# Head-wise attention in groups of four key tiles, with paired query blocks and maxima laid out by DMA

### Which function is being tuned?

```python
def _mha(x, kv, Wq, Wk, Wv, mask, causal):
    m = mask[:, None]
    Q = jnp.einsum('bsd,hdk->bhsk', x, Wq) * m
    K = jnp.einsum('bsd,hdk->bhsk', kv, Wk) * m
    V = jnp.einsum('bsd,hdk->bhsk', kv, Wv) * m
    energy = jnp.einsum('bhsk,bhtk->bhst', Q, K)
    lengths = jnp.sum(energy[:, :, 0, :] != 0, axis=-1)
    energy = jnp.where(cols[None, None, None, :] >= lengths[:, :, None, None], -jnp.inf, energy)
    if causal:
        energy = jnp.where(cols[None, :] > cols[:, None], -jnp.inf, energy)
    score = jax.nn.softmax(energy / jnp.sqrt(dk), axis=-1)
    return jnp.einsum('bhst,bhtk->bhsk', score, V) * m

z = _mha(x, x, Wq1, Wk1, Wv1, mask0, causal=True)
x1 = _layernorm(x + z, ln1_g, ln1_b)
z = _mha(x1, context, Wq2, Wk2, Wv2, mask1, causal=False)
x2 = _layernorm(x1 + z, ln2_g, ln2_b)
z = jnp.maximum(x2 @ fc1_w.T + fc1_b, 0.0) * mask0
x = _layernorm(x2 + (z @ fc2_w.T + fc2_b) * mask0, ln3_g, ln3_b)
scores = jnp.einsum('brd,bfd->brf', x, ctx)
out = x + jnp.einsum('brf,bfd->brd', jax.nn.softmax(scores, axis=-1), ctx)
```

### What was edited?

A head becomes two halves of four key tiles. In the causal stage the tiles are taken in the order 0, 7, 1, 6, 2, 5, 3, 4, and quarter r of TensorE holds query blocks r and 7 - r in place of r and r + 4; the output goes out in five DMAs per group of heads there. Value matmuls stand at the end of a half. The maxima are 8 columns, turned by one transpose into a maximum buffer; ScalarE and VectorE write their high and low parts to two small tiles, and two DMAs put each of those as one row into the query stack, so the 16 rows of maxima and the constant that spread them are gone. The constant, `minus` and `shift_hi` go, and the exponential scores have 98 rows in place of 113.

```diff
-M_ROWS = 1 + 2 * NC
-K_EXP = 3 * DK + M_ROWS
+K_EXP = K_MAX + 2
...
+    TILES = (0, 7, 1, 6, 2, 5, 3, 4) if causal else tuple(range(NC))
+    POS = {i: p for p, i in enumerate(TILES)}
+    HALVES = 2
+    T = NC // HALVES
     HEADS = GROUPS * HPG
     RING = 4
...
+    PAIRS = (0, 3, 1, 2)
+    READY = 3
...
+        def slot(n, j):
+
+            return SLOTS * n + POS[j]
+
+        def turn_slot(n):
+
+            return SLOTS * n + NC
+
+        Z_DMAS = 5 if causal else 1
...
+            def max_rows(n):
+
+                sp.wait_ge(row_hi_done, n + 1)
+                sp.dma_start(f32(qst[n % RING][K_MAX:K_MAX + 1, :]), f32(row_hi[n % 2][:, :])).then_inc(row_in[n % 2], 16)
+                sp.wait_ge(mx_read, turn_slot(n) + 1)
+                sp.dma_start(f32(qst[n % RING][K_MAX + 1:K_EXP, :]), f32(row_lo[n % 2][:, :])).then_inc(row_in[n % 2], 16)
...
+            max_rows(0)
             for n in range(HEADS):
                 if n + 2 < HEADS:
                     load(n + 2)
+                if n + 1 < HEADS:
+                    max_rows(n + 1)
...
-                m = NC * n + j
-                if j == 0:
+                m = slot(n, j)
+                if POS[j] == 0:
                     pe.wait_ge(qk_in[n % RING], 7 * 16 * (n // RING + 1))
-                wait(pe, red_done, m - 1)
+                wait(pe, mx_read, m - 1)
                 for h, a, z in query_tile_blocks(j):
                     last = pe.matmul(mx[m % 2][:, a:z], qst[n % RING][0:K_MAX, j * P:(j + 1) * P],
...
             def turn_max(n):
 
-                pe.wait_ge(red_done, NC * (n + 1))
-                pe.wait_ge(shift_hi_done, n + 1)
-                wait(pe, z_done, n - 1)
-                rows = acc[n % 2][:, 0:P]
-                pe.matmul(rows, shift[n % 2][:, :], ident[:, :], is_transpose=True, start=True, stop=False)
-                pe.matmul(rows, shift_hi[:, :], minus[:, :], start=False, stop=True).then_inc(shift_turned, 1)
-
-            def exp_tile(n, i):
-
-                if i == 0:
-                    pe.wait_ge(qrow_done, n + 1)
+                m = turn_slot(n)
+                pe.wait_ge(mx_read, m)
+                pe.transpose(mx[m % 2][0:NC, 0:P], shift[n % 2][:, :], ident[:, :]).then_inc(mx_done, 1)
+
+            def exp_tile(n, p):
+
+                i = TILES[p]
+                if p == 0:
+                    pe.wait_ge(row_in[n % 2], 32 * (n // 2 + 1))
                 for x, (h, a, z) in enumerate(key_tile_blocks(i)):
-                    k = e_before[i] + x
+                    k = e_before[p] + x
...
             def quarters(n, at, lhs, weights, present, start):
 
 
-                by_quarter = weights[:, :].rearrange("p (a r s) -> p r a s", a=2, s=P)
+                blocks = weights[:, :].rearrange("p (j s) -> p j s", s=P)
                 last = None
                 for r in range(HPG):
-                    halves = [a for a in range(2) if present(HPG * a + r)]
+                    j = query_blocks(r)
+                    halves = [a for a in range(2) if present(j[a])]
                     if not halves:
                         continue
-                    lo, hi = halves[0], halves[-1] + 1
-                    dst = acc[n % 2][r * DK:(r + 1) * DK, at + lo * P:at + hi * P].rearrange("p (a s) -> p a s", s=P)
-                    last = pe.matmul(dst, lhs, by_quarter[:, r, lo:hi, :], start=start, stop=False,
+                    lo, hi = halves[0], halves[-1]
+                    dst = acc[n % 2][r * DK:(r + 1) * DK, at + lo * P:at + (hi + 1) * P].rearrange("p (a s) -> p a s", s=P)
+                    last = pe.matmul(dst, lhs, blocks[:, j[lo]:j[hi] + 1:j[1] - j[0], :], start=start, stop=False,
                                      tile_position=(0, r * DK), skip_group_check=True)
                 return last
...
+            def values(n, h):
+
+                if h == 0:
                     pe.wait_ge(v_in[n % RING], 16 * (n // RING + 1))
-                pe.wait_ge(exp_done, NE * n + e_before[2 * k + 2])
+                    wait(pe, z_done, n - 1)
+                pe.wait_ge(exp_done, NE * n + e_before[T * (h + 1)])
                 if causal:
-                    pe.wait_ge(cut_done, NC * n + 2 * k + 2)
-                for i in (2 * k, 2 * k + 1):
-                    last = quarters(n, 0, vst[n % RING][:, i * DK:(i + 1) * DK], pt[n % 2][i], from_tile(i), i == 0)
-                if causal:
-                    if k:
-                        last = pair_sum(n, k - 1)
-                    if k == UNITS - 1:
-                        last = pair_sum(n, k)
-                elif k == UNITS - 1:
-                    sums(n, pt[n % 2][NC - 2], from_tile(0))
-                    sums(n, pt[n % 2][NC - 1], from_tile(0))
-                    pe.wait_ge(sum_done, CHAIN * (n + 1))
-                    last = sums(n, chain[n % 2], from_tile(0))
+                    pe.wait_ge(cut_done, NC * n + T * (h + 1))
+                if h:
+                    if causal:
+                        pair_sum(n, 0)
+                        pair_sum(n, 1)
+                    else:
+                        sums(n, pt[n % 2][NC - 2], from_tile(0))
+                        sums(n, pt[n % 2][NC - 1], from_tile(0))
+                for p in range(T * h, T * (h + 1)):
+                    i = TILES[p]
+                    last = quarters(n, 0, vst[n % RING][:, i * DK:(i + 1) * DK], pt[n % 2][i], from_tile(i), p == 0)
+                if h:
+                    if causal:
+                        pair_sum(n, 2)
+                        last = pair_sum(n, 3)
+                    else:
+                        pe.wait_ge(sum_done, CHAIN * (n + 1))
+                        last = sums(n, chain[n % 2], from_tile(0))
                 last.then_inc(av_done, 1)
...
-            def unit(n, k):
-                ahead, j0, j1 = MAX_AHEAD[k]
-                exp_tile(n, 2 * k)
-                if n + ahead < HEADS:
-                    max_tile(n + ahead, j0)
-                    max_tile(n + ahead, j1)
-                if k == TURN_ACC_UNIT and n:
-                    turn_acc(n - 1)
-                exp_tile(n, 2 * k + 1)
-                if k == TURN_UNIT and n + 1 < HEADS:
-                    turn_max(n + 1)
-                if k:
-                    values(n, k - 1)
-                elif n:
-                    values(n - 1, UNITS - 1)
+            def first_half(n):
+                for x in range(T):
+                    exp_tile(n, x)
+                    if n + 1 < HEADS:
+                        max_tile(n + 1, TILES[T + x])
+                if n:
+                    values(n - 1, 1)
+
+            def second_half(n):
+                for x in range(T):
+                    exp_tile(n, T + x)
+                    if x == 0 and n + 1 < HEADS:
+                        turn_max(n + 1)
+                    if x == T - 1 and n:
+                        turn_acc(n - 1)
+                    if n + 2 < HEADS:
+                        max_tile(n + 2, TILES[x])
+                values(n, 0)
 
             pe.wait_ge(ready, READY)
-            for j in range(NC):
+            for j in TILES:
                 max_tile(0, j)
             turn_max(0)
-            for j in range(NC // 2):
+            for j in TILES[:T]:
                 max_tile(1, j)
             for n in range(HEADS):
-                for k in range(UNITS):
-                    unit(n, k)
-            values(HEADS - 1, UNITS - 1)
+                first_half(n)
+                second_half(n)
+            values(HEADS - 1, 1)
...
-            def exps(n, i):
-                if i == 0:
-                    wait(act, av_done, UNITS * (n - 1))
+            def exps(n, p):
+                i = TILES[p]
+                if p == 0:
+                    wait(act, av_done, HALVES * (n - 1))
                 for x, (h, a, z) in enumerate(key_tile_blocks(i)):
-                    k = e_before[i] + x
+                    k = e_before[p] + x
...
-            def shift_parts(n):
-                act.wait_ge(red_done, NC * (n + 1))
-                wait(act, shift_turned, n)
-                act.activation(shift_hi[:, 1:M_ROWS].rearrange("p (t c) -> p t c", t=2),
-                               shift[n % 2][:, 1 + NC:M_ROWS].unsqueeze(1).broadcast_to([P, 2, NC]), ACT.Copy)                   .then_inc(shift_hi_done, 1)
+            def max_row_hi(n):
+                m = turn_slot(n)
+                act.wait_ge(mx_done, m + 1)
+                wait(act, row_in[n % 2], 32 * (n // 2))
+                act.activation(row_hi[n % 2][:, :], mx[m % 2][0:NC, 0:P], ACT.Copy).then_inc(row_hi_done, 1)
...
-                for i in range(NC):
-                    exps(n, i)
-                    if i == 1 and n:
+                for p in range(NC):
+                    exps(n, p)
+                    if p == T and n:
                         copy_acc(n - 1)
-                    if i == SPLIT_TILE and n + 1 < HEADS:
-                        shift_parts(n + 1)
```

(120 more changed lines are left out.)

24 lines of the change are left out of this document (9 added, 15 removed).

### Where does the old version spend its time?

The page is one execution under the profiler, slowest core; times in us unless marked ns, Lnnn a source line. Parts: engine busy times, 40 slices in busy tenths (PEclk is TensorE's granted clock), DMA queues, the critical chain, the costliest instruction groups (busy, mean ns, idle before and its releaser), DMA issues. The chain is left out here.

```text
span 3259.1 us, 54153 instructions
## 1 busy us (share of the span) xinstructions
PE 2871.9 (88%) x20864; PEld 2055.0 (63%) x20864; DVE 1989.7 (61%) x3213; ACT 1384.2 (42%) x2817; POOL 1440.7 (44%) x1292
## 2 busy tenths in 40 slices
PE   7997899999999114999799999999999589699999
PEld 6886666666666113788466666666665477587777
DVE  5342666666666445543477777777776688534443
ACT  1221455555555342111166666666666244222222
POOL 0000566666666331000188888888888455200000
PEclk9999899999999556999799999999999799899999
DMA  6554333333332998654322323223231432222210
GB/s 247 182 212 154 89 90 91 105 94 95 93 87 71 181 180 203 219 201 183 103 70 64 89 69 82 72 68 82 64 82 42 140 103 91 91 94 93 91 39 33
DMA packets 239203, 361.80 MB, mean 111 GB/s; under 512 B 28066, under 2 KB 142882, under 8 KB 238948
## 3 DMA queue, kind: packets, MB, share of 16 engines
q1 hardware_dynamic: 238948, 358.34, 37.5%
HBM read 223.49 MB, written 134.76 MB: 110 GB/s over the span
## 5 line engine op out<-in xcount | busy, mean ns | idle before, releaser
L695 DVE TENSOR_REDUCE cross_shift<-cross_mx 128x1 f32<-128x1024 f32 x512 | 603.2, 1220 | 200.0 <-PE cross_mx L505 198.0
L618 ACT ACTIVATE cross_weights<-cross_et 128x512 f32<-128x512 f32 x1024 | 555.7, 595 | 228.1 <-PE cross_et L525 227.4
L664 POOL TENSOR_TENSOR cross_chain<-cross_chain,cross_weights 128x1024 f32<-128x1024 f32 x256 | 612.9, 2394 | 76.5 <-ACT cross_weights L618 48.8
L691 DVE CUSTOM_DVE_ANT_0 self_mx<-self_mx,self_tri 128x128 f32<-128x128 f32 (+7 forms) x512 | 381.6, 776 | 199.1 <-PE self_mx L505 199.1
L618 ACT ACTIVATE self_weights<-self_et 128x512 f32<-128x512 f32 (+3 forms) x768 | 361.9, 490 | 305.6 <-PE self_et L525 293.4
L525 PE MATMUL cross_et<-cross_q_stack,cross_k_stack 113*128 113x512 f32 x1024 | 370.0, 441 | 2.8 <-ACT cross_weights L618 2.8
L656 POOL TENSOR_TENSOR self_pair<-self_weights 128x896 f32<-128x896 f32 (+3 forms) x256 | 327.8, 1281 | 66.5 <-ACT self_weights L618 45.2
L505 PE MATMUL cross_mx<-cross_k_stack,cross_q_stack 97*128 97x512 f32 x1024 | 285.6, 401 | 22.1 <-DMA cross_k_stack<-len_mask 20.4
L525 PE MATMUL self_et<-self_q_stack,self_k_stack 113*128 113x512 f32 (+3 forms) x768 | 277.7, 403 | 3.4 <-ACT self_weights L618 0.7
L539 PE MATMUL cross_acc<-cross_weights,cross_v 128*32 128x256 f32 x4096 | 273.9, 385 | 0.0
L525 PEld LDWEIGHTS cross_et<-cross_q_stack,cross_k_stack 113*128 113x128 f32 x1024 | 168.0, 188 | 165.0 <-ACT cross_weights L618 104.8
(11 more groups left out here) (194 smaller groups left out, 5140.2 us busy)
## 6 DMA issues: line engine op xcount, KB each, us to landing
self_k_stack<-k_split SPq DMA_DIRECT2D x192, 128.0 KB
self_q_stack<-q_split SPq DMA_DIRECT2D x192, 128.0 KB
cross_k_stack<-k_split SPq DMA_DIRECT2D x192, 128.0 KB
cross_q_stack<-q_split SPq DMA_DIRECT2D x192, 128.0 KB
proj_raw<-in_xt SPq DMA_DIRECT2D x16, 1024.0 KB, 8.2
v_heads<-proj_v_batch SPq DMA_DIRECT2D x8, 2048.0 KB, 7.7
q_split<-proj_stage0hi SPq DMA_DIRECT2D x16, 512.0 KB, 3.9
q_split<-proj_stage0lo SPq DMA_DIRECT2D x16, 512.0 KB, 4.8
```

Of the source, the lines that this page charges most:

```text
L618: act.activation(pt[n % 2][i][:, a:z], et[k % E_BANKS][:, 0:z - a], ACT.Exp, scale=SCALE)\
L664: pool.tensor_tensor(chain[n % 2][:, :], so_far[:, :], pt[n % 2][i][:, :], ALU.add).then_inc(sum_done, 1)
L691: dve.tensor_tensor_reduce(out=scores, in0=scores, in1=tri_sb[:, S - end:S], scale=-1.0, scalar=3e38, op0=ALU.add, op1=ALU.min, accum_out= ...
L695: dve.tensor_reduce(out, mx[m % 2][:, :], AX.X, ALU.max, negate=True).then_inc(red_done, 1)
```

### What were the times without the change?

| | us |
|---|---|
| median of 3 runs | 3262.28 |
| lowest, highest | 3260.21, 3273.18 |
| the profiled execution | 3260.82, with a span of 3259.1 |
| PE busy | 2871.9 (88%) |
| DVE busy | 1989.7 (61%) |
| POOL busy | 1440.7 (44%) |
| ACT busy | 1384.2 (42%) |

### What happened to the run time?

The edit cost 10.3% of the run time.

| | before | after |
|---|---|---|
| median of 4 runs, us | 3263.77 | 3603.78 |
| lowest, highest | 3260.21, 3273.18 | 3589.57, 3610.85 |
| ratio to the kernel before | 1 | 1.1031 (95% interval 1.099 to 1.1073) |
| profiled execution and its span | 3260.82, 3259.1 | 3610.85, 3608.8 |
| PE, DVE, ACT, POOL busy | 2871.9, 1989.7, 1384.2, 1440.7 | 3041.6, 1885.9, 1367.9, 1442.3 |

A forecast was written before the change was run, and what follows sets the result against it. TensorE was taken as the bound, with added in-order waiting: plus 1.8 us a cross head and 1.5 a self head, together 64 x 3.3 = 210 us, for 3,470 us, range 3,360 to 3,570.

The forecast's parts named there:

- The direction: Whole kernel: slower by over 0.5%, at chance 0.88.
- the first wait: Second half of a cross head: turned maxima read at 3.4 us, subtracted at 3.7; TensorE idles near 2, half about 6.7.
- The first step that failed: Half of four cross tiles: about 4.4 us, the 8 evictions end to end, where TensorE has 3.5 us of work.
- The second step that failed: Self attention: the same sum with narrower tiles gives about 12.7 us a head, plus 1.5.
- The savings: Each head: two transposing matmuls and the 17-row multiply removed, switches halved, for 0.5 us of TensorE time.
- The rival: Turned maxima: short stall as ScalarE runs ahead, 0.5 us back on 128 heads, 3,200 us; faster by over 0.5% 0.08.
- The row DMAs: Row copies of the maxima by DMA: several us to land, so they stay off the path.

### Why the prediction had the direction and one wait right, and the size too low

The main cause of the outcome: TensorE serves one program in order, and the change put two things into it that wait for buffers while nothing else can go ahead. First, once a head the turned maxima stay in one of the two maximum buffers until ScalarE, which has four exponentials and a copy before them, reads them; moving ScalarE's read forward, and nothing else, took the kernel from 3603.8 to 3400.0 us. Second, exponential and maximum tiles now alternate, where two maximum tiles used to stand between two exponential tiles; that alone, put into the kernel before by moving one line, cost 129 us (3409.9 beside 3281.1 us). With both undone and the value matmuls back in groups of two key tiles, but row DMAs, tile order, paired query blocks and the turn in a maximum buffer kept, the kernel took 3282.4 us beside 3281.1.

**The direction and the first wait were right.** The forecast said that ScalarE would read the turned maxima 3.4 us into the second half and VectorE would subtract at 3.7 us. The trace has 2.9 and 3.2 us (a half beginning at 2308.34, reads at 2311.28 and 2311.56), and the half takes 7.02 us where 6.7 was forecast. "TensorE idles near 2 us" measured 1.38 us, with further time inside the matmuls around it. The Trainium skill (Perfetto Trace Analysis, section "Identifying Performance Opportunities") says that the same gap repeating on the engine that should be saturated can mean too little SBUF or PSUM for the next tile; this trace agrees, with the gap of up to 1.4 us seen 57 times in a cross window of 990 us, and the buffer was short because its reader came late, as moving the read showed.

**The first step that failed is the cost of a group of four tiles.** The forecast put a half of four cross tiles at 4.4 us, ScalarE's eight exponentials end to end, and gave as the reason that four key tiles stand in a row. Measured, the half takes 5.03 us, and the runs show another reason: the order of exponential and maximum tiles. In alternation, two tiles took 2.58 us also with value matmuls behind every second tile, and with both maximum tiles between the two exponential tiles 2.10 us. Nor are the exponentials end to end: the eight of them (four pairs of 1.08 us) span 4.66 us, with about 0.1 us between pairs in which ScalarE waits for TensorE. They begin 0.60 us into the half and end 0.23 us behind the start of the value matmuls, which makes the 5.03 us. With 0.6 us in the first half and 0.3 in the second, a cross head took 17.1 us in place of 16.1: 64 us of the 134 by which the time was too low.

**The second step that failed is the self attention**, given as the same sum with narrower tiles, 12.7 us a head; it took 13.5, another 53 us. The forecast had nothing on the clock. TensorE's granted clock fell to 1.2 GHz behind the gap, and the mean over 500 us of the stage was 0.87 where it had been 1.00. What that costs is shown by the kernel with unpaired query blocks, where it falls in every second head only: 13.28 us at a mean of 0.98 and 14.02 at 0.89, with the same gap of 1.34 us in both. That is 0.74 us a head, by estimate 47 of the 53 us. With the read moved forward the clock stays at a mean of 0.99, and the head lost 1.82 us where a cross head lost 1.33.

Of the 17 us that are left of the 134, 9 lie outside the heads (331 of the 340 us are in them); the rest is rounding, as where the forecast took 16.1 less its 14.4 us for 1.8.

**The savings were there, and the waits covered them.** 0.5 us a head was forecast from two transposing matmuls fewer, the 17-row multiply gone and half the switches between kinds of matmuls. The two transposing matmuls became one of 8 columns (20736 matmuls in place of 20864, 128 fewer on 128 heads), and the multiply is VectorE's; in the two attentions TensorE waited for it nowhere in the trace of before. In that trace, the stretch from an exponential tile to the value matmuls behind it took 0.79 us with the two matmuls in it (2110.46 to 2111.25) and 0.68 us without (2102.50 to 2103.18), so they cost 0.11 us a head. Value matmuls and sums of a cross head took 5.30 us before, in four places, and 5.02 in two: 16 matmuls take 1.00 us with scores behind them and 0.88 with more of their kind. That makes by estimate some 0.4 us of the 0.5. The pairing of query blocks, which the forecast gave nothing, shortens a self head's value matmuls and sums behind its first half from 2.75 to 2.36 us. In the kernel with the order of before and groups of two, an undisturbed self head takes 10.63 us, against 11.27 before, and a cross head 0.12 us less than before.

**The rival was wrong.** It was that ScalarE would run ahead and the savings come out at 3,200 us. ScalarE cannot run ahead of two score banks that TensorE fills, and at the start of each half it had idled for 2.7 to 3.5 us.

**The row DMAs were judged right only as far as they land in time.** No wait on them is in the trace of the changed kernel. But SyncE issues them, and the output of a group in five DMAs, ahead of the loads for a later head, and in the self attention TensorE then waits for keys: 6.5 us in the changed kernel (8 times), none before, and 0.4 us with the output in one DMA and query blocks unpaired. In the kernel with the order of before these waits are 29.2 us in 14 heads, up to 3.4 us each, and with the lower clock behind some of them they cost about 43 us, as much as the shorter heads bring. Which of the row DMAs and the five output DMAs is to blame there was not tried.

One theory of mine was not borne out: that the length of the groups costs. Cutting the four-tile groups of value matmuls in two, with exponential and maximum tiles still in alternation, made the kernel slower, by 52 us with the read early and by 178 us with the read late, the latter in the self attention by the clock. No run had groups of four with both maximum tiles between two exponential tiles, so what such groups do in that order is not shown.

### What carries over to other kernels?

In an engine's program, the tile that takes a buffer and the reader that frees it have to be looked at together: find where the reader stands in its own engine's order, add up what is before it, and see what the first engine has to do meanwhile. A small intermediate result that moves into a ring of two buffers halves that ring for as long as it isn't read. Between two fillings of the same banks, put the work that needs no answer from the engine that empties them; one more tile there (0.45 us of matmuls) was worth 129 us over 128 heads here, more than the 52 us by which four tiles before the value matmuls did better than two, in alternation. And an unchanged time is not proof that an edit does nothing: undoing the pairing left 3604 us at 3608, by 0.39 us a self head lost and a clock that fell half as often. Look at single heads before calling it neutral.

### What did the runs show of the hardware that was not expected?

A gap of about 1.3 us a head (74.3 us in 57 heads) was followed by the lower clock in the self attention. Windows of the kernel after in one self head, a part of the gap and the time behind it (columns as above):

```profile
818.40:818.80 0.40, 0.00 (x0) 0.00 (x0) 0.12 (x1) 0.25 (x2) 0.19 (x1) 1.00 0.00 0
820.00:823.00 3.00, 3.00 (x17) 1.86 (x16) 2.48 (x7) 1.33 (x3) 1.61 (x3) 0.50 0.58 169
```

And the matmuls of the head before it, where the gap ends at 805.34:

```profile
805.34 0.74 PE L533 MATMUL self_mx<-self_k_stack,self_q_stack 97*128 97x512 f32 x2 [1.04 <-DVE self_row_lo L740]
...
807.10 1.06 PE L612 MATMUL self_acc<-all_ident,self_acc_sb 128*128 128x128 f32 x4
```

The clock was still at 2.4 GHz in the gap and at 1.2 GHz about 1 us behind its end, with TensorE busy again: four transposes take 1.06 us in place of the 0.60 of a cross head. In the cross attention a gap of 1.38 us a head left the clock at 1.00 in most heads of 17.08 us; in six of the 64 (three from 1842 us on, three from 2190 us on) it was 0.86 on average, and they took 18.8 to 19.2 us. With unpaired query blocks, every second self head had the fall behind the same gap of 1.34 us. So the length of the gap alone doesn't say whether the clock falls. The kernel with value matmuls behind every second tile and the late read had the same gap and 0.89 in the cross attention; which property of its order brings that out was not tried.
